# A two-layer decoder on one core: keys and values of the first cross attention made inside the Mamba loop, and value groups of its body issued together

## The chip, the cores and the metric

The kernel runs on one core of a Trainium2 chip. A core has five engines with instruction streams of their own: TensorE (PE; its weight loads are listed apart, as PEld), VectorE (DVE), ScalarE (ACT), GpSimd (POOL) and SyncE (SP, which here issues transfers). They meet through semaphores. The metric is the device time of one execution in microseconds; of several runs the median counts.

## The reference, cut to what matters

A batch of 8 sequences of 100 tokens, 128 wide, goes through two decoder layers, each with self mixing, cross attention to a context of 1444 tokens, and a feed-forward part, with a layer norm behind each of them. In layer 0 the self mixing is a Mamba scan in two directions over 256 inner channels and 16 states; the cross attention behind it has 16 heads of 8:

```python
def step(h, inp):
    dt_l, u_l, B_l, C_l = inp
    h = jnp.exp(dt_l[..., None] * A) * h + (dt_l * u_l)[..., None] * B_l[:, None, :]
    return (h, jnp.einsum('bdn,bn->bd', h, C_l))
...
q = heads(x @ Wq + bq); k = heads(ctx @ Wk + bk); v = heads(ctx @ Wv + bv)   # 16 heads of 8
y = concat(softmax(q @ k.T / sqrt(8)) @ v) @ Wo + bo
```

(The last two lines are put shortly.) The context is an input of the kernel and the same for both layers, so the keys and values of this attention do not depend on anything that the Mamba stage computes.

## The kernel before, in words

The activations stand transposed, features on partitions and the 800 tokens (T, two halves of HT = 400) in the free dimension. Each engine's program is written out by hand in its own order, one function per stage and engine (`pe_...`, `act_...`, `dve_...`, `pool_...`, `sp_...`); what one engine hands to another is counted by semaphores (`wait_ge`, `then_inc`). The change lies in two stages.

*The Mamba stage.* 64 units, each one direction, one half of the channels and one of the 16 states. In unit s POOL multiplies the input by the row of B (`input_of`, L453), which SyncE has broadcast from DRAM into one of four buffers (L503); ScalarE makes exp(dt A) into the banks of PSUM that the scan reads, one half after the other (`decay`, L382); VectorE scans both halves (L552) and weighs the states with C (L563), which TensorE has broadcast into PSUM from a row (`bcast_c`, L270); TensorE adds the weighed states of the unit before into y, in PSUM (`add_y`, L281). A scan follows the weighing of the unit before the last. Between units three delta projections are made (`spare_users`; TensorE L301, ScalarE L397 and L398), in two spare banks, 0 and 1. SyncE also loads weights and the first two contexts there.

*The first cross attention.* Scores are taken in bf16, in three parts per number: keys and queries are split in high, rest and rest of the rest, and the six products that matter are stacked in the contraction (96 rows, and a 97th with the row of maxima of the queries). So the keys of a batch are made (`pe_k`, L675), their high part and an f32 copy written by ScalarE (`act_kev`, L804 and L805), split by POOL (`pool_kcut`, L854 to L857), stored to DRAM (`k_parts`) and loaded again six times in stacked form (`sp_keys`, KST). A prologue does that for batches 0 and 1, splits the queries, and finds the maxima of batch 0. The body (`body`, once per batch; pairs of batches in a loop `Fori` of three turns and the last two batches behind it) goes over 12 key tiles of 128. In each stand four score groups (L759, heads in pairs, one of three PSUM banks each), ScalarE's exp of each (L827), and, for the tile before, two value groups (`pv`, L741: four f32 products with 32 columns of values and of the ones that give the denominators), one behind the second and one behind the fourth score group. In between TensorE makes scores of the next batch's high parts (`pe_max`, L706), one behind each score group of the first ten tiles (39 in all), into two banks, 3 and 4, of which VectorE takes the maxima (`dve_max`, L905). Keys of batch b + 2 and values of batch b + 1 (`pe_v`, L682; VectorE adds the bias, L895) are jobs in banks 6 and 7, and so are the row of maxima (`pe_mt`) and the denominators at the body's end (L783). SyncE's queue is worked off in order, so what stands behind a transfer or a wait in it starts later.

## Time and profile before

| | |
|---|---|
| median of three runs | 1150.68 us (1149.52 to 1154.80) |
| the profiled execution | 1146.67 us, its span 1144.90 us |
| mean granted TensorE clock | 0.942 of 2.4 GHz |
| busy share of the span | PE 85%, PEld 48%, DVE 65%, ACT 49%, POOL 43% |
| read from and written to DRAM | 68.43 MB, 10.00 MB |
| VectorE, scans L552 | 128, 977 ns each |
| ScalarE, decays L382 | 128, 594 ns each |
| TensorE, value passes L741 | 1536, 345 ns each, in groups of four or eight |
| TensorE, maxima L706 | 312, 398 ns each |
| VectorE, maxima L905 | 273, 653 ns each |

A mean of one matmul is the time from its start to its modelled end; since matmuls are pipelined, several in a row take less each. The share over the span says little here, since the stages have different limits: in the Mamba stage VectorE is busiest, in the attention TensorE.

### The profile page before, as it was taken

What the parts mean: (1) busy time and instruction counts of PE and PEld (TensorE: products, weight loads), DVE (VectorE), ACT (ScalarE), POOL (GpSimd) and SP (SyncE); (2) the same over time, 40 slices, a digit from 0 to 9 for tenths busy, and PEclk for the clock granted to TensorE, in tenths of its full rate; (3) what the DMA queues carried; (4) which work ended last, traced back from release to release, by engine and by line L of the source; (5) the groups of instructions that cost most, each with busy time, mean ns of one, the idle gap of its engine ahead of it and who ended that gap; (6) DMA issues with size and microseconds to landing.
All of it is one profiled execution on the core that took longest, in us unless ns stands there. A gap on an engine that the chain in (4) does not pass through costs nothing.

```text
span 1144.9 us, 18053 instructions
## 1 busy us (share of the span) xinstructions
PE 973.4 (85%) x5526; PEld 551.7 (48%) x5526; DVE 742.6 (65%) x1137; ACT 566.3 (49%) x1112; POOL 489.0 (43%) x336
## 2 busy tenths in 40 slices
PE   7566676665999799799997797899999999999876
PEld 3232333321544444444543454576667667666344
DVE  3689989969666566566811662686787678573252
ACT  3445444434566466466683574434434434434244
POOL 2596766533532332332100111076566657656001
PEclk9899999985999899899999899599999999999888
DMA  1364634208467737737712100201001000000010
GB/s 61 135 214 155 217 120 146 83 19 125 96 120 86 135 80 85 132 80 88 113 12 70 38 22 4 76 28 53 26 26 52 26 26 26 27 1 1 0 31 27
DMA packets 47941, 81.88 MB, mean 72 GB/s; under 512 B 13553, under 2 KB 27345, under 8 KB 47746
## 3 DMA queue, kind: packets, MB, share of 16 engines
q1 hardware_dynamic: 46722, 75.48, 29.3%
q10 hardware_dynamic: 1152, 5.50, 1.7%
q8 instruction: 44, 0.72, 0.3%
q14 instruction: 23, 0.19, 0.1%
HBM read 68.43 MB, written 10.00 MB: 69 GB/s over the span
## 4 chain that ended last, share of the span: by engine, by line
PE 55%; ACT 7%; DVE 7%; issue 6%; POOL 3%; ACTq 0%; POOLq 0%; DVEq 0%
PE ps L1396 8%; PE ps L1419 8%; PE ps L741 7%; PE ps L759 7%; PE ps L706 5%; PE ps L1363 4%; POOL arena L1508 3%; DVE arena L926 3%; PE ps L682 2%; PE ps L795 2%; PE ps L1134 2%; PE ps L675 2%; PE ps L1376 1%; PE ps L1437 1%; ACT arena L1236 1%
## 5 line engine op out<-in xcount | busy, mean ns | idle before, releaser
L1508 POOL TENSOR_TENSOR arena<-arena 128x800 f32<-128x800 f32 x96 | 182.6, 1902 | 133.7 <-ACT arena L1480 132.9
L827 ACT ACTIVATE arena<-ps 128x400 f32<-128x400 f32 (+1 forms) x384 | 172.4, 504 | 80.7 <-PE ps L759 78.1
L905 DVE TENSOR_REDUCE arena<-ps 128x1 f32<-128x512 f32 (+3 forms) x273 | 168.0, 653 | 54.9 <-PE ps L706 51.4
L1480 ACT ACTIVATE arena<-arena 128x400 f32<-128x400 f32 x192 | 100.4, 535 | 148.3 <-DVE arena L1536 148.1
L1536 DVE TENSOR_TENSOR arena<-ps,arena 128x400 f32<-128x400 f32 x192 | 106.6, 569 | 90.2 <-PE ps L1419 90.2
L1396 PE MATMUL ps<-arena 128*128 128x400 f32 (+1 forms) x384 | 151.7, 501 | 0.4 <-issue 0.4
L453 POOL TENSOR_TENSOR arena<-arena 128x800 f32<-128x800 f32 x63 | 119.0, 1893 | 50.2 <-DVE arena L552 44.2
L759 PE MATMUL ps<-arena 97*128 97x200 bf16 (+1 forms) x768 | 124.5, 254 | 16.0 <-issue 11.3
L706 PE MATMUL ps<-arena 128*128 128x512 bf16 (+3 forms) x312 | 121.5, 398 | 16.7 <-DVE arena L926 13.6
L552 DVE TENSOR_TENSOR_SCAN arena<-ps,arena 128x400 f32<-128x400 f32 x128 | 119.6, 977 | 18.6 <-ACT ps L382 8.6
L382 ACT ACTIVATE ps<-arena 128x396 f32<-128x396 f32 x128 | 75.2, 594 | 89.7 <-DVE arena L552 83.7
L854 POOL TENSOR_TENSOR arena<-arena 128x512 f32<-128x512 f32 (+1 forms) x24 | 26.8, 1116 | 189.2 <-ACT arena L805 164.7
L1518 DVE TENSOR_REDUCE arena<-ps 100x1 f32<-100x512 f32 (+1 forms) x168 | 105.2, 652 | 0.9
L741 PE MATMUL ps<-arena 128*32 128x200 f32 x1536 | 103.8, 345 | 0.1
L759 PEld LDWEIGHTS ps<-arena 97*128 97x128 bf16 (+1 forms) x768 | 59.7, 99 | 89.6 <-ACT arena L827 44.1
L281 PE MATMUL ps<-arena,weights_mamba 128*128 128x400 f32 x256 | 100.1, 515 | 0.0
L1363 PE MATMUL ps<-ctx_high,q_high 128*100 128x512 f32 (+1 forms) x192 | 90.5, 487 | 2.2 <-DVE q_low L1461 2.0
L270 PE MATMUL ps<-arena 128*128 128x400 bf16 x128 | 33.3, 342 | 68.2 <-DVE arena L563 64.6
L1396 PEld LDWEIGHTS ps<-arena 128*128 128x128 f32 (+1 forms) x384 | 71.4, 189 | 27.2 <-ACT arena L1480 4.6
L1419 PE MATMUL ps<-q_high,ctx_high 128*128 128x400 f32 x192 | 80.9, 422 | 0.2 <-DVE arena L1536 0.2
L1419 PE MATMUL ps<-q_low,ctx_high 128*128 128x400 f32 x192 | 67.2, 350 | 0.0
L1419 PE MATMUL ps<-q_high,ctx_low 128*128 128x400 f32 x192 | 67.0, 349 | 0.0
(205 smaller groups left out, 1426.2 us busy)
## 6 DMA issues: line engine op xcount, KB each, us to landing
arena<-b_rows SPq DMA_DIRECT2D x64, 400.0 KB, 3.5
arena<-k_parts SPq DMA_DIRECT2D x48, 361.0 KB, 13.2
k_parts<-arena SPq DMA_DIRECT2D x8, 1083.0 KB, 5.0
ctxT<-ctx_t SPq DMA_DIRECT2D x10, 722.0 KB, 4.2
arena<-ctx SPq DMA_DIRECT2D x8, 704.0 KB
ctxT<-ctx_t ACTq DMA_DIRECT2D x6, 722.0 KB, 4.9
weights_late<-pack_late SPq DMA_DIRECT2D x1, 1737.5 KB, 8.4
arena<-arena SPq DMA_DIRECT2D x16, 100.0 KB
```

The costliest lines, as they stand in the source:

```text
L453: nc.gpsimd.tensor_tensor(WIN[s % 3], DTU[d][h], BSB[s % BRING], ALU.mult).then_inc(win_ready, 1)
L552: nc.vector.tensor_tensor_scan(o, p, w, 0.0, ALU.mult, ALU.add).then_inc(scanned, 1)
L706: nc.tensor.matmul(PS[0:m, bank, 0:n], QM[u][:, t * 128:t * 128 + m], KH[u][:, at:at + n], start=True, stop=True).then_inc(mx_mm, 1)
L741: m = nc.tensor.matmul(PS[32 * j:32 * j + 32, 5, 2 * L * r:2 * L * (r + 1)], VA[u][:, kt, p, :], PT[kt % 2][:, p * 2 * L:(p + 1) * 2 * L], ...
L759: m = nc.tensor.matmul(PS[0:n, unit % 3, i * 2 * L:(i + 1) * 2 * L], KST[u][0:97, p, kt * 128:kt * 128 + n], QS[u][0:97, p * 2 * L:(p + 1) ...
L827: nc.scalar.activation(PT[kt % 2][0:n, g * HT:(g + 1) * HT], PS[0:n, unit % 3, 0:HT], ACT.Exp).then_inc(exp_done, 1)
L905: nc.vector.tensor_reduce(MX[0:m, t, c:c + 1], PS[0:m, 3 + unit % 2, 0:KC[c][1]], X_AXIS, ALU.max).then_inc(mx_read, 1)
L1363: nc.tensor.matmul(PS[0:L, bank, 0:n], QH5[u][:, h * L:(h + 1) * L], CTH[u][:, at:at + n], start=True, stop=True).then_inc(mx5_mm, 1)
L1396: m = nc.tensor.matmul(PS[:, 4 + g, 0:HT], CN[u][0:n, kt, :], PT5[kt % 2][0:n, g * HT:(g + 1) * HT], start=(kt == 0), stop=(kt == KT - 1))
L1419: m = nc.tensor.matmul(PS[0:n, unit % 2, 0:HT], k_[u][:, kt * 128:kt * 128 + n], q_[u][:, g * HT:(g + 1) * HT], start=(q_ is QH5 and k_ is ...
L1508: nc.gpsimd.tensor_tensor(DS[0:n, :], PT5[kt % 2][0:n, :], (ZERO if kt == 0 else DS)[0:n, :], ALU.add).then_inc(ds5, 1)
L1536: nc.vector.tensor_tensor(PT5[kt % 2][0:n, g * HT:(g + 1) * HT], PS[0:n, unit % 2, 0:HT], SHIFT5[u][0:n, g * HT:(g + 1) * HT], ALU.add).th ...
```

## The change

The keys and values of all eight batches are made inside the Mamba loop and kept in DRAM. From unit 8 on each batch has seven units. TensorE makes three key products and three value groups in the two spare banks; the split of the keys is done in PSUM: ScalarE writes the high part in bf16, TensorE adds the product of a negated identity with it to the same bank, which leaves the rest there, ScalarE writes that, and so once more. ScalarE writes the values into a stage of 17 columns for each pair of heads (16 and a column of ones); the bias of the values is folded into the bias of the output (BO2). SyncE loads the contexts, stores the keys in three parts (`k_parts`, now with a place for each batch) and the values (`v_rows`). The buffers for the weighed states become three instead of two.

In the attention the key and value jobs are gone from prologue and body on TensorE, ScalarE, VectorE and POOL; SyncE loads high parts (`load_kh`), stacked keys and values from DRAM. The score groups have four banks, 0, 1, 2 and 6, one for each of the four groups of a tile, instead of three in turn. Both value groups of a tile are issued behind the second score group of the next one, and have 17 columns instead of 32. In the prologue VectorE makes the blocked queries of batch 0 and POOL splits the queries, where it was the other way round.

Cut to its core (lines with --- say the stage and engine):

```diff
--- the Mamba stage: buffers, and the table of turns
-        PAD, BRING = NC - 1, 4
+        PAD, BRING, GRING = NC - 1, 4, 3
+        KPARTS = [k16(3 * S).rearrange("p (i n) -> p i n", i=3) for _ in range(2)]
+        NEGI = b16(128)
+        VSTAGE = f32(KT * 8 * 17)
+        VST = VSTAGE.rearrange("p (t g n) -> p t g n", t=KT, g=8)
+        KH = [b16(S) for _ in range(2)]
-        LATER = (((1, 0), 5, 11), ((1, 1), 18, 24), ((0, 1), 34, 40))
+        LATER = (((1, 0), 4, 10), ((1, 1), 21, 27), ((0, 1), 35, 41))
+        HOIST0, HOIST = 8, 7
+        K_TURN = {(0, 0): (0, 0), (1, 0): (0, 1), (2, 0): (0, 2), (3, 0): (1, 0), (4, 0): (1, 1), (5, 0): (1, 2), (1, 1): (2, 0), (2, 1): (2, 1), (3, 1): (2, 2)}
+        V_TURN = {(6, 0): 0, (4, 1): 1, (5, 1): 2}
--- TensorE, Mamba loop
+            def contexts(s):
+                b, r = hoist_turn(s)
+                for bank in range(2):
+                    if (r, bank) in K_TURN:
+                        c, step = K_TURN[r, bank]
+                        at, n = KC[c]
+                        if step == 0:
...
+                            m = nc.tensor.matmul(PS[:, SPARE_BANK + bank, 0:n], wts["l0_wk"], CT[b % 2][:, at:at + n], start=True, stop=True)
+                        else:
...
+                            nc.tensor.wait_ge(hk_ev, k_count(b, bank, r - 1, step - 1))
+                            m = nc.tensor.matmul(PS[:, SPARE_BANK + bank, 0:n], NEGI, KPARTS[b % 2][:, step - 1, at:at + n], start=False, stop=True, skip_group_check=True)
+                        m.then_inc(hk_mm, 1)
+                    if (r, bank) in V_TURN:
...
+                            m = nc.tensor.matmul(PS[0:n, SPARE_BANK + bank, i * 128:i * 128 + 128], CT[b % 2][:, at:at + n], wts["l0_wv"], start=(i == 0), stop=True, skip_group_check=True)
+                        m.then_inc(hv_mm, 1)
-                spare_users(s)
+                side_users(s)
+                contexts(s)
--- ScalarE, Mamba loop
             for s in range(UNITS1):
-                if s + 1 < UNITS1:
-                    for j in range(2):
+                for j in range(2):
+                    if s + 1 < UNITS1:
                         decay(s + 1, j)
-                spare_users(s)
+                    contexts(s, j)
+                side_users(s)
--- SyncE, Mamba loop (ahead of the unit's B row)
+                if s == 5:
+                    nc.sync.dma_start(packs["l0x"], a["pack_l0x"]).then_inc(ld["l0x"], 16)
+                    load_ctx(nc.sync, 0, 0)
...
+                if s >= HOIST0 + 2 * HOIST - 2 and r == HOIST - 2 and b + 1 < B:
+                    nc.sync.wait_ge(hv_mm, 3 * b)
+                    load_ctx(nc.sync, b + 1, (b + 1) % 2)
+                if s >= HOIST0 and r == 5 and b >= 1:
+                    store_k(b - 1)
+                if s >= HOIST0 and r == 6 and b >= 1:
+                    store_v(b - 1)
--- VectorE, Mamba loop
-                if s >= 2:
-                    nc.vector.wait_ge(y_added, s - 1)
+                if s >= GRING:
+                    nc.vector.wait_ge(y_added, s - GRING + 1)
--- attention, TensorE
-            for c in range(3):
-                pe_k(c, 0, *turn(c))
             nc.tensor.wait_ge(q_cut, 2)
             for unit in range(MAXU):
                 pe_max(unit, 0, 0, True)
-            pe_mt(0, *turn(3))
-            for c in range(3):
-                pe_v(c, 0, *turn(4 + c))
-            nc.tensor.wait_ge(ctx_ld[1], 16)
-            for c in range(3):
-                pe_k(c, 1, *turn(7 + c))
+            pe_mt(0, 0)
...
-                nc.tensor.wait_ge(exp_done, b * UNITS + (4 * kt + 2 * r + 2 + 3))
+                nc.tensor.wait_ge(exp_done, b * UNITS + (4 * kt + 2 * r + 2 + 4))
-                    m = nc.tensor.matmul(PS[32 * j:32 * j + 32, 5, 2 * L * r:2 * L * (r + 1)], VA[u][:, kt, p, :], PT[kt % 2][:, p * 2 * L:(p + 1) * 2 * L],
+                    m = nc.tensor.matmul(PS[32 * j:32 * j + 17, 5, 2 * L * r:2 * L * (r + 1)], VA[u][:, kt, p, :], PT[kt % 2][:, p * 2 * L:(p + 1) * 2 * L],
...
-                            m = nc.tensor.matmul(PS[0:n, unit % 3, i * 2 * L:(i + 1) * 2 * L], KST[u][0:97, p, kt * 128:kt * 128 + n], QS[u][0:97, p * 2 * L:(p + 1) * 2 * L],
+                            m = nc.tensor.matmul(PS[0:n, QK_BANKS[g], i * 2 * L:(i + 1) * 2 * L], KST[u][0:97, p, kt * 128:kt * 128 + n], QS[u][0:97, p * 2 * L:(p + 1) * 2 * L],
...
-                        if kt > 0 and g % 2 == 1:
-                            pv(b, u, kt - 1, g // 2)
-                    if more and kt in V_AT:
-                        pe_v(V_AT.index(kt), 1 - u, *job(f"V{V_AT.index(kt)}", b, more))
...
+                        if kt > 0 and g == 1:
+                            for r in range(2):
+                                pv(b, u, kt - 1, r)
--- attention, SyncE
             sp_queries(QS[0], qs_ld, 0)
-            sp_keys(0, 0)
-            sp_mrow(0, 0, turn(3))
             sp_keys(1, 1)
+            sp_values(1, 1)
+            sp_mrow(0, 0, 1)
...
+                if more == 2:
+                    nc.sync.wait_ge(mx_mm, b * MAXU + MAXU)
+                    load_kh(b + 2, u)
                 if more:
-                    sp_mrow(b + 1, 1 - u, job("M", b, more))
+                    sp_mrow(b + 1, 1 - u, b * 2 + 2)
                 if more == 2:
-                    sp_keys(b + 2, u, [(unit_done, b * UNITS + UNITS)])
+                    nc.sync.wait_ge(unit_done, b * UNITS + UNITS)
+                    sp_keys(b + 2, u)
+                    nc.sync.wait_ge(acc_free, b + 2)
+                    sp_values(b + 2, u)
```

On TensorE, in the body of the attention, over half a key tile and a little more, before (L759 is a score group, L706 a maximum, L741 a value group):

```order
L741 MATMUL ps<-arena 32x200 x4
L756 REGISTER_ALU
L759 MATMUL ps<-arena 128x200 x2
L704 REGISTER_ALU
L706 MATMUL ps<-arena 128x512
L756 REGISTER_ALU
L759 MATMUL ps<-arena 128x200 x2
L704 REGISTER_ALU
L706 MATMUL ps<-arena 128x420
L741 MATMUL ps<-arena 32x200 x4
```

and in the changed kernel, where L868 is a score group, L817 a maximum and L849 a value group:

```order
L865 REGISTER_ALU
L868 MATMUL ps<-arena 128x200 x2
L815 REGISTER_ALU
L817 MATMUL ps<-arena 128x512
L849 MATMUL ps<-arena 17x200 x4
L846 REGISTER_ALU
L849 MATMUL ps<-arena 17x200 x4
L865 REGISTER_ALU
L868 MATMUL ps<-arena 128x200 x2
L815 REGISTER_ALU
L817 MATMUL ps<-arena 128x512
```

The value group that stood behind the tile's fourth score group has moved ahead of the third, right behind the other.

On SyncE, at the start of the attention, before (L989 stores the split keys, L992 loads them stacked, L997 and L998 load the row of maxima):

```order
L1010 DMA q_parts<-arena 128x800 x3
L981 DMA arena<-q_parts 8x8x100 x12
L989 DMA k_parts<-arena 128x3x1444
L992 DMA arena<-k_parts 16x8x1444 x6
L997 DMA arena<-arena 1x12x128
L998 DMA arena<-arena 1x16x4
L989 DMA k_parts<-arena 128x3x1444
L992 DMA arena<-k_parts 16x8x1444 x6
```

and in the changed kernel (L1032 loads the keys stacked, L1036 the values, L1040 and L1041 the row of maxima):

```order
L1032 DMA arena<-k_parts 16x8x1444 x6
L1036 DMA arena<-v_rows 128x1632
L1054 DMA arena<-arena 1x8x1444 x2
L1057 DMA q_parts<-arena 128x800 x3
L1026 DMA arena<-q_parts 8x8x100 x12
L1032 DMA arena<-k_parts 16x8x1444 x6
L1036 DMA arena<-v_rows 128x1632
L1040 DMA arena<-arena 1x12x128
L1041 DMA arena<-arena 1x16x4
```

The stacked keys of batch 0 have moved ahead of the queries, and those of batch 1 ahead of the row of maxima.

On ScalarE, in the Mamba loop, where before each unit had `L382 ... x2`, there stand now for one and a half units of a batch (L448 is a decay of one half, L484 the eviction of a key product, L497 of a value group):

```order
L448 ACTIVATE ps<-arena 128x4x99
L484 ACTIVATE arena<-ps,weights_l0x 128x512
L448 ACTIVATE ps<-arena 128x4x99
L497 ACTIVATE arena<-ps 128x32x16
```

An eviction has come to stand between the decays of the two halves, and another behind them.

## Rows read from the trace of the kernel before

**Rows 1.** Busy time by stretch; columns: stretch, us, PE, PEld, DVE, ACT, POOL, clock, DMA, GB/s.

```profile
180.00:232.00 52.00, 33.15 (x108) 15.56 (x109) 50.23 (x57) 20.41 (x35) 29.88 (x16) 1.00 0.31 102
```

**Rows 2.** Timeline: a Mamba unit, the last weighing; start, us, engine, line, operation, tiles, [idle <-releaser].

```profile
110.48 0.96 DVE L563 TENSOR_TENSOR arena<-arena,ps 128x800 f32<-128x800 f32 x1
111.53 1.87 DVE L552 TENSOR_TENSOR_SCAN arena<-ps,arena 128x400 f32<-128x400 f32 x2
111.92 1.51 PE L281 MATMUL ps<-arena,weights_mamba 128*128 128x400 f32 x4
112.55 0.59 ACT L382 ACTIVATE ps<-arena 128x396 f32<-128x396 f32 x1 [1.36 <-DVE arena L552]
113.43 0.59 ACT L382 ACTIVATE ps<-arena 128x396 f32<-128x396 f32 x1 [0.28 <-DVE arena L552]
...
232.56 0.99 DVE L563 TENSOR_TENSOR arena<-arena,ps 128x800 f32<-128x800 f32 x1 [0.68 <-PE ps L270]
```

**Rows 3.** Timeline of a Mamba unit with a delta projection, ScalarE and VectorE.

```profile
101.31 0.59 ACT L397 ACTIVATE arena<-ps,weights_mamba 128x400 f32<-128x400 f32 x1 [3.14 <-PE ps L301]
...
103.01 1.87 DVE L552 TENSOR_TENSOR_SCAN arena<-ps,arena 128x400 f32<-128x400 f32 x2 [1.75 <-ACT ps L382]
```

**Rows 4.** Timeline of a key tile in the attention's body, TensorE and VectorE.

```profile
357.30 0.16 PEld L741 LDWEIGHTS ps<-arena 128*32 128x32 f32 x8 [0.30 <-ACT arena L827]
...
357.96 0.38 PE L706 MATMUL ps<-arena 128*128 128x512 bf16 x1
...
358.36 0.34 PE L706 MATMUL ps<-arena 128*128 128x420 bf16 x1
358.38 3.25 DVE L905 TENSOR_REDUCE arena<-ps 128x1 f32<-128x512 f32 x5 [0.28 <-PE ps L706]
...
358.63 0.55 PE L741 MATMUL ps<-arena 128*32 128x200 f32 x8
...
359.11 0.34 PE L759 MATMUL ps<-arena 97*128 97x200 bf16 x2
...
359.29 0.38 PE L706 MATMUL ps<-arena 128*128 128x512 bf16 x1
...
359.51 0.34 PE L759 MATMUL ps<-arena 97*128 97x200 bf16 x2
...
359.99 0.55 PE L741 MATMUL ps<-arena 128*32 128x200 f32 x8
```

**Rows 5.** Timeline, TensorE: a turn of the pair loop, and the denominators at bodies' ends.

```profile
375.82 0.26 PE L759 MATMUL ps<-arena 97*128 97x200 bf16 x1 [3.10 <-issue]
...
505.49 0.90 PE L783 MATMUL ps<-arena,weights_mamba 128*128 128x400 f32 x2
...
544.88 0.90 PE L783 MATMUL ps<-arena,weights_mamba 128*128 128x400 f32 x2
...
581.80 0.94 PE L783 MATMUL ps<-arena,weights_mamba 128*128 128x400 f32 x2 [0.70 <-DVE arena L972]
...
606.97 0.94 PE L783 MATMUL ps<-arena,weights_mamba 128*128 128x400 f32 x2 [0.70 <-DVE arena L972]
```

**Rows 6.** Timeline: a value group, a key product, and its eviction.

```profile
299.21 1.16 PE L682 MATMUL ps<-weights_l0x,ctxT 128*128 128x128 f32 x8
...
307.12 1.13 PE L675 MATMUL ps<-ctxT,weights_l0x 128*128 128x512 f32 x2
...
308.72 0.69 ACT L804 ACTIVATE arena<-ps,weights_l0x 128x512 bf16<-128x512 f32 x1 [1.85 <-PE ps L675]
```

**Rows 7.** A row of the DMA issues (KB, us to landing), and a stretch's busy time.

```profile
k_parts<-arena SPq DMA_DIRECT2D x8, 1083.0 KB, 5.0
...
57.00:58.00 1.00, 0.08 (x1) 0.00 (x0) 1.00 (x2) 0.71 (x2) 1.00 (x2) 1.00 1.03 420
```

**Rows 8.** Attention's prologue: a stretch's busy time, and the first score group.

```profile
283.00:285.00 2.00, 0.00 (x0) 0.00 (x0) 1.94 (x5) 0.06 (x1) 0.00 (x0) 0.50 1.06 123
...
293.31 0.34 PE L759 MATMUL ps<-arena 97*128 97x200 bf16 x2
```

More of the change, by code:

```diff
@@ L185, in build, with hoist_turn, side_bank, k_count @@
         SPARE_BANK, C_BANK, Y_BANK, DEC_BANK = 0, 2, 4, 6
-        LATER = (((1, 0), 5, 11), ((1, 1), 18, 24), ((0, 1), 34, 40))
+        LATER = (((1, 0), 4, 10), ((1, 1), 21, 27), ((0, 1), 35, 41))
+        HOIST0, HOIST = 8, 7
+        K_TURN = {(0, 0): (0, 0), (1, 0): (0, 1), (2, 0): (0, 2), (3, 0): (1, 0), (4, 0): (1, 1), (5, 0): (1, 2), (1, 1): (2, 0), (2, 1): (2, 1), (3, 1): (2, 2)}
+        V_TURN = {(6, 0): 0, (4, 1): 1, (5, 1): 2}
+        def hoist_turn(s):
+            return ((s - HOIST0) // HOIST, (s - HOIST0) % HOIST) if s >= HOIST0 else (0, -1)
+        def side_bank(at, j):
+            return j if at < HOIST0 else 1
+        def k_count(b, bank, turn, step):
+            order = [(r, bk) for r in range(HOIST) for bk in range(2) if (r, bk) in K_TURN]
+            return 9 * b + order.index((turn, bank)) + 1
+        def v_count(b, bank, turn):
+            order = [(r, bk) for r in range(HOIST) for bk in range(2) if (r, bk) in V_TURN]
+            return 3 * b + order.index((turn, bank)) + 1
         def unit1(s):
@@ L627, in build @@
         den_mm, rd_ready, accn_ready = sem("den_mm"), sem("rd_ready"), sem("accn_ready")
-        def job(name, b, more):
-            bank, turn = JOBS[more][name]
-            return bank, b * 4 + (PRO + 1 + turn)
-        def turn(n):
-            return n % 2, n // 2 + 1
         def rows(kt):
@@ L810, in act_xattn0 @@
                 nc.scalar.activation(half(QP[0], j), half(Q32, j), ACT.Copy).then_inc(q_hi, 1)
-            for c in range(3):
-                act_kev(c, 0, 0, *turn(c))
             for unit in range(MAXU):
@@ L826, in body @@
                         nc.scalar.wait_ge(unit_done, b * UNITS + unit + 1)
[L827 to L831 removed]
+                        nc.scalar.activation(PT[kt % 2][0:n, g * HT:(g + 1) * HT], PS[0:n, QK_BANKS[g], 0:HT], ACT.Exp).then_inc(exp_done, 1)
@@ L832, in body @@
                     if more and kt == M_AT:
-                        bank, free = job("M", b, more)
                         nc.scalar.wait_ge(mt_mm, b + 2)
                         nc.scalar.wait_ge(mrow_ld, b * 32 + 32)
-                        nc.scalar.activation(MB[0:TILES, :], PS[0:TILES, 6 + bank, 0:128], ACT.Copy).then_inc(job_free[bank], 1)
-                bank, free = job("D", b, more)
+                        nc.scalar.activation(MB[0:TILES, :], PS[0:TILES, JOB_BANK, 0:128], ACT.Copy).then_inc(job_free, 1)
@@ L838, in body @@
                 nc.scalar.wait_ge(den_mm, b + 1)
                 nc.scalar.wait_ge(accn_ready, b + 1)
-                nc.scalar.activation(RD, PS[:, 6 + bank, 0:HT], ACT.Ln).then_inc(job_free[bank], 1)
-                nc.scalar.wait_ge(job_free[bank], free + 1)
+                nc.scalar.activation(RD, PS[:, JOB_BANK, 0:HT], ACT.Ln).then_inc(job_free, 1)
+                nc.scalar.wait_ge(job_free, b * 2 + (3 if more else 2))
                 nc.scalar.activation(RD, RD, ACT.Exp, scale=-1.0).then_inc(rd_ready, 1)
@@ L880, in body @@
+            block_queries(nc.gpsimd, 1, 1)
             def body(b, u, more):
@@ L882, in body @@
                     nc.gpsimd.wait_ge(mx_mm, b * MAXU + MAXU)
-                    block_queries(b + 2, u)
-                    for c in range(3):
-                        pool_kcut(c, b + 2, u, *job(f"K{c}", b, more))
+                    block_queries(nc.gpsimd, b + 2, u)
                 nc.gpsimd.wait_ge(rd_ready, b + 1)
@@ L1003, in sp_xattn0 @@
         def sp_xattn0():
-            nc.sync.wait_ge(x_ready, 2)
+            nc.sync.wait_ge(op_done, 2)
+            nc.sync.wait_ge(kp_st, 16 * B)
+            nc.sync.wait_ge(v_st, 16 * B)
+            sp_keys(0, 0)
+            sp_values(0, 0)
             nc.sync.wait_ge(one_row, 1)
```

306 lines of the change are left out of this document (155 added, 151 removed).

## The prediction

> **What bounds the kernel now.** I read first how busy the engines are by stage, then the order of time inside one unit of two stages, then the ends of the attention's bodies, last the transfers. The change touches the Mamba loop (64 units, up to the last weighing, which ends at 232.56 + 0.99 = 233.55 [rows 2]) and the first cross attention behind it (to the last denominators' product, 606.97 [rows 5]).
>
> In the undisturbed part of the Mamba loop VectorE works 50.23 us of 52.00 [rows 1]: it is the bound, with two scans (1.87 us) and a weighing (0.96) per unit, 2.84 in all. TensorE has 33.15 us of work there, ScalarE 20.41. Inside a unit the order is [rows 2]: the weighing ends at 110.48 + 0.96 = 111.44; TensorE then broadcasts the next C and adds the weighed state to y (111.92, done at 113.43); ScalarE's decay for one half follows the scan of that half (112.55 after the scan that began at 111.53), the other half's comes 0.88 later. Slack is about 1.3 us on ScalarE, no more: where ScalarE waits for a product of TensorE ahead of its decays, VectorE pays at once. The trace has the case: the delta projection's Abs waits 3.14 us for L301, and the next scan starts 1.75 us late [rows 3].
>
> In the attention's body TensorE is always issuing, and the maxima hold it back a little. A half key tile (two score groups, two maxima, one value group of eight passes) takes 359.99 - 358.63 = 1.36 us, and two halves 359.99 - 357.30 = 2.69 [rows 4]. VectorE's five reductions in a row take 3.25, 0.65 each; so four maxima are 2.6 us of VectorE in 2.69, and VectorE is all but the bound there too. The maxima have two banks. From the denominators' starts: a body with key and value jobs 544.88 - 505.49 = 39.4 us, the seventh (values only) 581.80 - 544.88 = 36.9, the last (no jobs, no maxima) 606.97 - 581.80 = 25.2 [rows 5].
>
> **The change, part by part.** The sum is made against the profiled execution, 1146.67 us (span 1144.90 and 1.77 around it), which lies 0.35% under the median of 1150.68; differences are then put on the median.
>
> *Mamba loop, ScalarE.* Eight batches take seven units each, from unit 8 to the end. Per batch ScalarE gets nine key evictions (0.69 each [rows 6]) and three or four for the values, at most two per unit, one behind each decay: 2 x 0.59 + 2 x 0.69 = 2.56 of 2.84, so it fits by sum. By order it does not always. TensorE issues the jobs of a unit behind the y sums, ScalarE evicts the first of them between the decay of half 0 and that of half 1. With rows 2: product ready at 113.43 + 1.13 (a key product) = 114.56 or + 1.16 (a value group) [rows 6]; eviction hands over some 0.6 later, 115.2; decay 0.59, 115.8; the scan of the second half would have begun at 111.53 + 1.87 + 0.96 + 0.94 = 115.3. It is late by 0.5 us. A bank-0 turn is of that kind three times of seven (two key products, one value group); the other four are the bf16 products with the negated identity, ready at 113.43 + 0.38 (the time of a 512-column bf16 maximum in rows 4) and just in time. 3 x 0.5 x 8 = 12 us. Bounds: 0 if each wait is taken up by what follows, 14 if handing over takes the whole 0.69. I take 12, since rows 3 show such a wait passed on in full.
>
> *Mamba loop, TensorE.* Per batch three key products (about 1.0 of engine time), six negated ones (0.25), three value groups (1.0): 7.5 us on top of 7 x 1.7 = 11.9; 19.4 of 19.9. It just fits, and is worth nothing or the same 12 once more; I take 0. The third G buffer lets the y sums lag by a unit; it gives back nothing where VectorE is the bound.
>
> *Mamba loop, transfers.* SyncE's queue gets, ahead of the B rows that the scans need, the l0x weights and the first context together (1.24 MB at 420 GB/s [rows 7] is 2.9 us, at a place where the loop already waits for its B rows), and per batch one context, one K store and one V store, 722 + 1083 + 816 KB. In seven units that is 2.62 MB beside 2.8 MB of B rows, 272 GB/s against 420: it fits by sum. The first two K stores are waited for by SyncE before the next B row is issued, about 5.0 us each [rows 7]; four B buffers hide most of that. I take 3 + 3 = 6; bounds 3 and 14.
>
> *Prologue.* Gone from TensorE are three value groups and three key products, after which the first score stands at 293.31 [rows 8]. I cost this at nothing, since something else is late: the row of maxima (sp_mrow) is now issued behind sp_keys and sp_values of batch 1 on the same queue. One set of stacked keys is 2.17 MB, and at the 123 GB/s and full engines of 283 to 285 us it needs 17.6 us [rows 8]. Two sets, two value blocks of 2 us, the q parts and the stacked queries (which wait for a landing between) fill about 51 us from some 7 us after the loop's end: 233.5 + 7 + 51 = 291.5, against 293.3. I take 0; bounds -10 (the row does not queue: maxima end about 279, first score 283) and +3.
>
> *Body.* Off TensorE: the jobs. On it: nothing. But the order changes. After two maxima come two value groups, not one, and VectorE has no third maximum until they are through. The chain of one key tile is then: value groups 2 x 0.48 (358.63 to 359.11 each), score 0.18, maximum to reduction 0.42 (the maximum at 359.29 against its like), two reductions 2 x 0.65, and from there, by the maximum that waited for that bank, to the next value group 0.27 (358.63 less 358.36, the start of the half's second maximum): 3.13 us, say 3.1, all from rows 4. The fourth score bank does not enter it. So a key tile costs 3.1, also where no job stood and 2.69 was paid. A maximum takes 0.21 of TensorE (0.22 at 359.51 - 359.29 for 512 columns, fewer for every third), so a tile without maxima 2.69 - 4 x 0.21 = 1.85. A body, by estimates from these: the first tile, which has no value group yet, 2.2 (three reductions and the way to them), the second 3.0, seven at 3.1, the tenth, of three maxima, 2.9, and the last two with the tail 6.9 (25.2 less ten tiles of 1.85, and 0.2 as both groups now stand behind the second score): 36.7. Against 39.4 that is -2.7 for six bodies, 0 for the seventh, +0.2 for the last: -16; I take -14, as tails add up. Bounds: -41 if 2.69 holds in every tile, -4 if the chain is 3.3.
>
> *The passes of 17 columns.* The eight weight loads of a value group take 0.16 us and begin with the first of its passes, which take 0.55 [rows 4]; I cost narrower ones at nothing. The Trainium skill ("TensorE: Matmul & The Clock Gate", section "LDWEIGHTS (loading the stationary operand)") says that a load's time goes with its columns; by it half of 0.16 would go, 0.08 x 24 x 8 = 15 us at the very most.
>
> *Turn of the pair loop.* The two returns cost 3.10 us of issue at 375.82 and more behind it [rows 5]. The stacked keys' load now starts right there instead of after a store. Bounds 0 and +4; I take +2.
>
> Sum: 12 + 6 + 0 - 14 + 2 = +6 us, 1152.7 in the profiled execution's terms, 1157 on the median.
>
> **Rivals.**
> 1. The maxima do not starve. For it: reductions and scores overlap well in rows 4, and the jobs' banks are free. Against it: the wait for the bank is in the code, two banks stay two, and VectorE has 0.09 us to spare in a tile. Then six bodies come to 33 (39.4 less 6.4), the seventh to 33: -41 in place of -14, and the total is -21: 1130.
> 2. What the loop hides. ScalarE's lateness is absorbed (0 to 3 in place of 12): total about -4, 1147 to 1151, no difference that can be told. For it: ScalarE is busy only 20.41 of 52 us [rows 1]. Against it: rows 3.
> 3. The burst. On the slower side beyond the forecast: context, K store and V store, 2.62 MB, stand ahead of two B rows in a row once per batch. At 420 GB/s that is 6.2 us, and four buffers give some 8.5 less a landing of 3.5; at 300 GB/s it is 8.7, and each of seven bursts costs 3 us more. From about 350 GB/s on down it decides: +20 more, 1177.
>
> **How the numbers follow.** A measurement of this kernel can tell about 0.5%, 5.75 us. Forecast (1151 to 1164) 0.37; rival 1 (1120 to 1142) 0.29; rival 2 0.25; rival 3 0.09. Faster: rival 1 and a little of rival 2, 0.32; same: most of rival 2 and the near edge of the forecast, 0.29; slower: the rest, 0.39. Range 1129 to 1176; the forecast's own is 1151 to 1164.
>
> **What would show it.** Step by step: in the Mamba loop, scans waiting for L448 (decay) by about half a microsecond in the units with a key or value product in bank 0, and VectorE's last weighing some 18 us later; a prologue that ends with the first score waiting for the row of maxima while the queue still carries stacked keys; in the bodies TensorE waiting for the reductions at the second maximum of each tile, starts of value groups 3.1 us apart, a body of 37 us. Wrong it is if the tiles keep 2.7 us, if the loop's end moves by under 10 or over 27 us, or if the first score comes 8 us earlier after the loop than now.

## The result and the profile after

The changed kernel takes 1136.43 us in the median of four runs (1128.52 to 1139.31), the kernel before 1150.81 beside it: the ratio is 0.984, its 95% interval 0.980 to 0.987. It is faster by 1.6%, where a slowdown of 0.5% was forecast. The profiled execution took 1138.49 us, its span 1136.7. The table below goes by the two profiled executions, which differ by 8.2 us, while the medians differ by 14.4: the one before lies below its median, the one after above it.

| stretch (us) | before | after | difference | forecast |
|---|---|---|---|---|
| from the span's start to the end of the Mamba loop | 233.55 | 256.89 | +23.3 | +18 |
| from there to the first score | 59.76 | 59.33 | -0.4 | 0 |
| eight bodies, without what the third and fifth take beyond the others | 298.1 | 274.0 | -24.1 | -14 |
| turn of the pair loop: what the third and fifth body take more | 15.5 | 1.0 | -14.5 | +2 |
| from the last denominators to the end | 537.9 | 545.5 | +7.6 | 0 |
| span | 1144.9 | 1136.7 | -8.2 | +6 |

The marks are those of [rows 2, 5, 8]. In the timeline of the changed kernel they are the last weighing (L699), the first score group (L868), and the denominators (L884) of the second to the eighth body (us from the start, duration, engine, line, operation, tiles, [idle before it <- what ended that]):

```profile
255.90 0.99 DVE L699 TENSOR_TENSOR arena<-arena,ps 128x800 f32<-128x800 f32 x1 [0.85 <-PE ps L302]
...
316.22 0.51 PE L868 MATMUL ps<-arena 97*128 97x200 bf16 x2 [11.55 <-DMA arena<-arena]
...
388.19 0.93 PE L884 MATMUL ps<-arena,weights_mamba 128*128 128x400 f32 x2 [0.78 <-DVE arena L1017]
...
389.32 0.34 PE L868 MATMUL ps<-arena 97*128 97x200 bf16 x2 [0.20 <-issue]
...
424.20 0.93 PE L884 MATMUL ps<-arena,weights_mamba 128*128 128x400 f32 x2 [0.77 <-DVE arena L1017]
...
459.68 0.93 PE L884 MATMUL ps<-arena,weights_mamba 128*128 128x400 f32 x2 [0.77 <-DVE arena L1017]
...
495.61 0.93 PE L884 MATMUL ps<-arena,weights_mamba 128*128 128x400 f32 x2 [0.77 <-DVE arena L1017]
...
531.10 0.93 PE L884 MATMUL ps<-arena,weights_mamba 128*128 128x400 f32 x2 [0.77 <-DVE arena L1017]
...
566.51 0.94 PE L884 MATMUL ps<-arena,weights_mamba 128*128 128x400 f32 x2 [0.70 <-DVE arena L1017]
...
591.22 0.94 PE L884 MATMUL ps<-arena,weights_mamba 128*128 128x400 f32 x2 [0.70 <-DVE arena L1017]
```

A body is 35.5 us (531.10 - 495.61), the seventh 35.4, the last 24.7; in [rows 5] they were 39.4, 36.9 and 25.2. The row at 389.32 answers to the one at 375.82 in [rows 5]: it is the first score behind a turn of the pair loop, and TensorE now stands 0.20 us ahead of it, not 3.10. What the turn costs shows in the bodies behind it. The denominators of the second to the fourth body in the kernel before (the fifth is at 505.49 in [rows 5]):

```profile
371.81 0.90 PE L783 MATMUL ps<-arena,weights_mamba 128*128 128x400 f32 x2
...
419.02 0.90 PE L783 MATMUL ps<-arena,weights_mamba 128*128 128x400 f32 x2
...
458.41 0.90 PE L783 MATMUL ps<-arena,weights_mamba 128*128 128x400 f32 x2
```

The third and fifth body, each the first of a pair, take 47.2 and 47.1 us there, the fourth 39.4; in the changed kernel they take 36.0 and 35.9, the fourth 35.5. The row at 316.22 shows what the first score waits for: 11.55 us, for a transfer.

In the Mamba loop the waits of the scans (L688) grew. The waits of the changed kernel from 36 to 257 us (engine and line, what it waited for: us in all, times, the longest):

```profile
DVE arena L688 <- ACT ps L448: 18.2, 21, 3.5
DVE arena L688 <- POOL arena L562: 17.1, 8, 5.4
...
POOL arena L562 <- DMA arena<-b_rows: 49.1, 10, 10.1
```

and of the kernel before, from 36 to 234 us:

```profile
DVE arena L552 <- ACT ps L382: 8.6, 5, 2.9
...
DVE arena L552 <- POOL arena L453: 5.2, 3, 2.4
...
POOL arena L453 <- DMA arena<-b_rows: 2.9, 1, 2.9
```

So 9.6 us of the 23.3 came by the decays and 11.9 by GpSimd, which itself waited 49.1 us for rows of B, against 2.9.

The key tile of the body, between starts of its two value groups, in the timeline of the changed kernel's sixth body:

```profile
499.77 0.87 PE L849 MATMUL ps<-arena 128*17 128x200 f32 x16
500.58 0.35 PE L868 MATMUL ps<-arena 97*128 97x200 bf16 x2
...
501.18 2.47 DVE L956 TENSOR_REDUCE arena<-ps 128x1 f32<-128x512 f32 x4 [0.65 <-PE ps L817]
...
501.93 0.35 PE L817 MATMUL ps<-arena 128*128 128x420 bf16 x1 [0.22 <-DVE arena L956]
...
502.85 0.88 PE L849 MATMUL ps<-arena 128*17 128x200 f32 x16
...
505.83 0.88 PE L849 MATMUL ps<-arena 128*17 128x200 f32 x16
...
508.73 0.88 PE L849 MATMUL ps<-arena 128*17 128x200 f32 x16
```

Tiles are 3.08, 2.98 and 2.90 us long, against the 2.69 of [rows 4]: VectorE stands 0.65 us for want of a maximum, and then TensorE 0.22 for VectorE.

The last stretch has the same instructions in both kernels. Its busy time, before and then after (stretch, us, PE, PEld, DVE, ACT, POOL, granted clock, DMA share, GB/s):

```profile
607.00:1144.90 537.90, 482.61 (x2162) 319.42 (x2162) 318.46 (x536) 237.79 (x443) 228.60 (x150) 0.93 0.10 30
```

```profile
591.20:1136.70 545.50, 488.72 (x2162) 322.85 (x2162) 318.39 (x536) 237.72 (x443) 228.50 (x150) 0.92 0.10 29
```

The counts agree, and only TensorE's time and clock differ. In the profiles of the experiments below it takes between 537.1 us (the kernel before without its loop) and 546.8 (the changed kernel with 32 columns), and 537.9 or 545.1 in two that differ from the changed kernel in the Mamba loop alone. The 7.6 us are not put down to the change here; whether some of them belong to it stays open.

### The profile page after: what moved, and what is told of

Same layout as the page of the kernel before. It is cut to its first block, busy times and chain, and to the rows that moved or that the text cites. A ratio compares the mean times of both kernels' runs of the same rounds, so it can differ in the third digit from the quotient of the medians.

```text
span 1136.7 us, 18132 instructions
## 1 busy us (share of the span) xinstructions
PE 975.0 (86%) x5538; PEld 567.0 (50%) x5582; DVE 720.2 (63%) x1105; ACT 590.5 (52%) x1168; POOL 408.9 (36%) x263
## 4 chain that ended last, share of the span: by engine, by line
PE 48%; DVE 12%; issue 7%; ACT 6%; POOL 3%; DMA 1%; another core or an unknown queue 1%; ACTq 0%; DVEq 0%; POOLq 0%; SPq 0%
PE ps L1449 8%; PE ps L1472 8%; PE ps L817 7%; PE ps L849 5%; DVE arena L956 5%; PE ps L1416 3%; POOL arena L1561 3%; PE ps L868 3%; DVE arena L977 3%; PE ps L896 3%; PE ps L1187 2%; PE ps L1490 2%; ACT arena L1289 1%; PE ps L1429 1%; PE ps L1179 1%
## 5 line engine op out<-in xcount | busy, mean ns | idle before, releaser
L956 DVE TENSOR_REDUCE arena<-ps 128x1 f32<-128x512 f32 (+3 forms) x273 | 165.1, 653 | 61.8 <-PE ps L817 55.8
L688 DVE TENSOR_TENSOR_SCAN arena<-ps,arena 128x400 f32<-128x400 f32 x128 | 121.6, 981 | 40.1 <-ACT ps L448 18.2
L562 POOL TENSOR_TENSOR arena<-arena 128x800 f32<-128x800 f32 x63 | 118.3, 1894 | 73.9 <-DMA arena<-b_rows 49.1
L868 PE MATMUL ps<-arena 97*128 97x200 bf16 (+1 forms) x768 | 119.9, 252 | 16.7 <-DMA arena<-arena 11.6
L817 PE MATMUL ps<-arena 128*128 128x512 bf16 (+3 forms) x276 | 108.0, 401 | 26.4 <-DVE arena L956 11.5
L949 POOL TENSOR_TENSOR arena<-arena 128x400 f32 (+1 forms) x8 | 8.3, 1035 | 269.8 <-ACT arena L924 269.8
L868 PEld LDWEIGHTS ps<-arena 97*128 97x128 bf16 (+1 forms) x768 | 64.5, 98 | 68.2 <-issue 39.5
L448 ACT ACTIVATE ps<-arena 128x396 f32<-128x396 f32 x128 | 75.0, 591 | 30.5 <-DVE arena L688 21.4
L849 PE MATMUL ps<-arena 128*17 128x200 f32 x1536 | 87.6, 336 | 2.8 <-ACT arena L915 2.7
L817 PEld LDWEIGHTS ps<-arena 128*128 128x128 bf16 (+1 forms) x312 | 30.6, 99 | 75.1 <-DVE arena L956 47.4
```

The lines of the kernel that those rows point to most:

```text
L562: nc.gpsimd.tensor_tensor(WIN[s % 3], DTU[d][h], BSB[s % BRING], ALU.mult).then_inc(win_ready, 1)
L688: nc.vector.tensor_tensor_scan(o, p, w, 0.0, ALU.mult, ALU.add).then_inc(scanned, 1)
L817: nc.tensor.matmul(PS[0:m, bank, 0:n], QM[u][:, t * 128:t * 128 + m], KH[u][:, at:at + n], start=True, stop=True).then_inc(mx_mm, 1)
L849: m = nc.tensor.matmul(PS[32 * j:32 * j + 17, 5, 2 * L * r:2 * L * (r + 1)], VA[u][:, kt, p, :], PT[kt % 2][:, p * 2 * L:(p + 1) * 2 * L], ...
L868: m = nc.tensor.matmul(PS[0:n, QK_BANKS[g], i * 2 * L:(i + 1) * 2 * L], KST[u][0:97, p, kt * 128:kt * 128 + n], QS[u][0:97, p * 2 * L:(p + ...
L956: nc.vector.tensor_reduce(MX[0:m, t, c:c + 1], PS[0:m, 3 + unit % 2, 0:KC[c][1]], X_AXIS, ALU.max).then_inc(mx_read, 1)
```

## Experiments

Each ran with the kernel before beside it; the ratio is to that, with its 95% interval. Theories: A, the turn of the pair loop made TensorE wait for code that was fetched again, and the shorter loop does without; C, two banks starve the maxima; E and G, loads that are waited for, and late products, are what the Mamba loop lost.

**The turn of the pair loop.** The loop written out, in the kernel before and in the changed one:

```diff
-            with engine.Fori(0, B // 2 - 1) as pair:
-                for u in range(2):
-                    body(pair * 2 + u, u, 2)
+            for b in range(B - 2):
+                body(b, b % 2, 2)
```

> The kernel before, with the three turns of the attention's pair loop written out one after the other, nothing else. Theory A (the jump back costs: TensorE's code is fetched anew there, and its clock falls in the gap): the third and fifth body, 47.2 and 47.1 us before, come to 39.4 like the others, some 15 us less in all, about 1135. Rival B (the start of a pair waits for the key jobs and their store, which the change has taken away): both stay at 47, the time at 1150.

> The changed kernel with the pair loop written out. Theory A: its turns have next to no gap left (bodies of 36.0 and 35.9 beside 35.5), so at most 1 us less. Rival B the same. If it is over 5 us faster, the turns still cost something that the bodies' lengths hide.

The kernel before without its loop took 1136.17 us (0.987, 0.981 to 0.992), as little as the changed kernel. Its denominators, second to fifth body:

```profile
370.59 0.90 PE L782 MATMUL ps<-arena,weights_mamba 128*128 128x400 f32 x2
...
409.75 0.90 PE L782 MATMUL ps<-arena,weights_mamba 128*128 128x400 f32 x2
...
448.90 0.90 PE L782 MATMUL ps<-arena,weights_mamba 128*128 128x400 f32 x2
...
488.06 0.90 PE L782 MATMUL ps<-arena,weights_mamba 128*128 128x400 f32 x2
```

The third to the fifth body are 39.2 us each; the 47 is gone, and with it rival B, since key jobs and stores are all still there. The changed kernel without its loop took 1132.39 (0.982, 0.975 to 0.989), too near to the changed kernel to tell; its third and fifth bodies are 35.5 and 35.4.

What is fetched shows in the queues' part of the profile (queue, kind: packets, MB, share of 16 engines). The profile does not name the engine of an instruction queue; that q8 carries TensorE's code is read from the last run of this part, where nothing but TensorE's products was lengthened and q8's packets came back. The kernel before, from 421 to 508 us, which is one turn:

```profile
q1 hardware_dynamic: 4368, 6.97, 53.0%
...
q8 instruction: 9, 0.15, 0.8%
```

The changed kernel from 390 to 531 us, nearly two turns, has one queue only:

```profile
q1 hardware_dynamic: 8172, 14.00, 68.0%
```

Nine instruction packets of 16 KB come in this turn of the loop before and as many in the next, none in the changed one once its first turn is done. Around the jump of the kernel before (371.8 to 378.5 us) the queues show

```profile
q1 hardware_dynamic: 179, 0.52, 20.0%
q8 instruction: 2, 0.03, 2.0%
```

so TensorE stands while two packets come, and other transfers leave the queues mostly idle. Written out, six bodies fetch

```profile
q8 instruction: 18, 0.29, 0.6%
```

in the kernel before (294 to 528 us) and

```profile
q8 instruction: 15, 0.25, 0.5%
```

in the changed one (316 to 530): a pair of bodies is 6 packets of code there and 5 here. (Written out, it lacks the loop's register arithmetic: TensorE has 1653 records in a turn of the loop before, some 200 of them without a counterpart.) To see whether length decides, the changed loop was made longer, first a little (each product for the maxima in two halves), then much (each score product in two halves too):

```diff
-            nc.tensor.matmul(PS[0:m, bank, 0:n], QM[u][:, t * 128:t * 128 + m], KH[u][:, at:at + n], start=True, stop=True).then_inc(mx_mm, 1)
...
+                for i in range(2):
+                    w = n // 2
+                    mm = nc.tensor.matmul(PS[0:m, bank, i * w:(i + 1) * w], QM[u][:, t * 128:t * 128 + m], KH[u][:, at + i * w:at + (i + 1) * w], start=(i == 0), stop=True, skip_group_check=True)
+                mm.then_inc(mx_mm, 1)
```

> The changed kernel with each product for the maxima in the pair loop and behind it issued as two halves of its columns into the same bank: TensorE has then 738 products (each with its weight load) per turn of the pair loop, where it has 660 in the changed kernel and 720 in the one before. Theory A (the length of the loop's code decides): instruction packets come in each turn again, none in the changed kernel between 390 and 531 us, and bodies three and five are longer by some 6 to 8 us than two, four and six; the other bodies grow by what the added products cost, some 2 to 4 us each. Rival B: bodies three and five stay within 1 us of the others, as in the changed kernel.

> The changed kernel with the products for the maxima in two halves and those for the scores in four quarters (100 columns each): 930 products per turn of the pair loop on TensorE, against 660 in the changed kernel, 738 in the run before this and 720 in the kernel before. Theory A (code that does not fit is fetched anew in each turn; where the limit lies depends on where the loop begins in its blocks, so that 738 could still fit): 16 KB instruction packets in all three turns, and a third and fifth body at least 5 us longer than the second of its pair. Rival B (no such limit; the gap in the kernel before came from something else): again no packet between the first turn's end and the loop's.

The first took 1138.08 us (0.987, 0.982 to 0.992) and missed what theory A expected: no packet between 390 and 531 us, bodies of 36.0 and 36.0 at the turns beside 35.6. Its second body is 42.3 us long, with a stop of 5.16 us in the first turn, where code is fetched in any case. The second took 1198.1 us in its one run, most of it for the added products, and showed the turn again. Its denominators of the second to the fifth body, and the instruction packets from 395 to 640 us:

```profile
395.85 0.93 PE L891 MATMUL ps<-arena,weights_mamba 128*128 128x400 f32 x2 [0.77 <-DVE arena L1024]
...
449.14 0.93 PE L891 MATMUL ps<-arena,weights_mamba 128*128 128x400 f32 x2 [0.77 <-DVE arena L1024]
...
491.81 0.93 PE L891 MATMUL ps<-arena,weights_mamba 128*128 128x400 f32 x2 [0.77 <-DVE arena L1024]
...
544.45 0.93 PE L891 MATMUL ps<-arena,weights_mamba 128*128 128x400 f32 x2 [0.77 <-DVE arena L1024]
...
q8 instruction: 25, 0.41, 0.8%
```

The third and fifth bodies take 53.3 and 52.6 us, the fourth 42.7. So the mechanism stands: a loop whose code does not stay is fetched in each turn and TensorE waits. What decides whether it stays is open. The count of products does not give the limit: 738 a turn stayed, 720 in the kernel before did not. Nor does the count of all of TensorE's records in a turn (products, weight loads, register arithmetic and the rest): 1676 in the run that stayed, 1653 in the kernel before, 1520 in the changed kernel, 2060 in the longest loop. So it is not shown that the changed loop stays because it is shorter. Where a loop begins within its packets may decide between such near lengths; that was not tried.

**The body.** One run gave bank 6 to the maxima, which leaves the score groups three banks in turn; the other set the value groups apart:

```diff
-            bank = FIRST_BANKS[unit % 5] if first else 3 + unit % 2
+            bank = FIRST_BANKS[unit % 5] if first else MAX_BANKS[unit % 3]
...
--- the other
-                        if kt > 0 and g == 1:
-                            for r in range(2):
-                                pv(b, u, kt - 1, r)
+                        if kt > 0 and g % 2 == 1:
+                            pv(b, u, kt - 1, g // 2)
```

> The changed kernel with bank 6 given to the maxima (three banks) and the score groups back at three; both value groups still behind the second score group. Theory C (two banks starve VectorE of maxima while two value groups pass): a key tile falls from 3.02 to about 2.7 us, 8 tiles x 0.3 x 7 bodies = 17 us less than the changed kernel. Rival D (the tile's length comes from the scores, exp and value groups, not from the maxima's banks): 3.0 stays, no difference, or some us more for want of the fourth score bank.

> The changed kernel with the value groups apart again, one behind the second and one behind the fourth score group; four score banks, two for the maxima. Theory C: a key tile of about 2.7 us, 17 us less than the changed kernel, as in the run with three banks for the maxima. Rival D: 3.0 stays and the time too.

Three banks took 1115.79 us (0.967, 0.961 to 0.973). In the timeline of its fifth body:

```profile
452.35 6.70 DVE L956 TENSOR_REDUCE arena<-ps 128x1 f32<-128x512 f32 x11 [1.89 <-PE ps L817]
...
454.48 0.87 PE L849 MATMUL ps<-arena 128*17 128x200 f32 x16
...
456.95 0.87 PE L849 MATMUL ps<-arena 128*17 128x200 f32 x16
...
459.43 0.88 PE L849 MATMUL ps<-arena 128*17 128x200 f32 x16
```

VectorE does at least eleven reductions without a pause, and a tile is 2.47 us, four times 0.61: VectorE's own work is now the bound. Groups apart took 1126.53 (0.977, 0.971 to 0.983); tiles are 2.70 us by the starts of their value groups, bodies 33.5. The gain was 10 us in the median and not 17, and the bodies together are 10.4 shorter: 2.0 each, not 2.4, while the second grew to 37.6. Rival D falls in both for the tiles with maxima. The want of the fourth score bank shows all the same where there are no maxima: in the last body of the run with three banks for them a tile takes 2.02 us, not 1.80, and the body 28.2, not 24.7.

**The Mamba loop.** First SyncE's loads, then TensorE's order:

```diff
-            if b < 2:
-                nc.sync.wait_ge(kp_st, 16 * b + 16)
-                load_kh(b, b)
+                if s >= HOIST0 and r == 1 and b in (2, 3):
+                    nc.sync.wait_ge(kp_st, 16 * (b - 1))
+                    load_kh(b - 2, b - 2)
...
-                if s == 5:
-                    nc.sync.dma_start(packs["l0x"], a["pack_l0x"]).then_inc(ld["l0x"], 16)
-                    load_ctx(nc.sync, 0, 0)
--- the other
-                    for j in range(2):
-                        add_y(s - 1, j)
-                side_users(s)
                 contexts(s)
+                if s > 0:
+                    for j in range(2):
+                        add_y(s - 1, j)
+                side_users(s)
```

(The two loads of unit 5 now stand ahead of the loop.)

> The changed kernel with two things moved on SyncE in the Mamba loop: the l0x weights and the first context are loaded ahead of the loop instead of at unit 5, and the high parts of the first two batches' keys are loaded again two batches' turns later instead of right behind their store, so that no landing is waited for ahead of a B row. Theory E (the 12 us that the scans wait longer for GpSimd in the changed kernel, 17.1 against 5.2, come from these two places, not from the sum of the transfers): the loop ends some 10 us earlier, the time is about 1126. Rival F (the stores and contexts crowd the queue throughout): 3 us at most.

> The changed kernel with TensorE's key products and value groups ahead of the sums into y in each Mamba unit instead of behind them. Theory G (scans wait for a decay because ScalarE stands at an eviction whose product comes late; 18.2 us of waits for the decay, 8.6 before): the product is ready some 1.5 us earlier, about 9 us of these waits go, the time is about 1128. Rival H (the evictions themselves are too much for ScalarE, or the y sums then come late and hold up the weighing): no difference, or slower.

The loads took 1117.83 us (0.970, 0.965 to 0.975); the loop ends at 242.94, 14.0 earlier. (The median is 18.6 less than the changed kernel's; in the profiled execution the last stretch is shorter too, 537.9 against 545.5, which the edit does not touch.) Its scans wait for GpSimd as before the change (5.2), for the decays about as in the changed kernel:

```profile
DVE arena L687 <- ACT ps L448: 16.6, 22, 3.6
DVE arena L687 <- POOL arena L562: 5.0, 3, 2.2
```

Theory E holds; GpSimd still waits 39.5 us for rows of B there, but scans wait no longer for GpSimd than before the change. Products first took 1133.16 (0.983, 0.977 to 0.988), no difference to the changed kernel:

```profile
DVE arena L689 <- ACT ps L449: 22.5, 9, 4.1
...
ACT arena L467 <- PE ps L339: 27.3, 6, 5.7
```

Waits fell from 21 to 9 in number, but grew: the edit had left the delta projection (L339) behind the sums, and ScalarE stood 27.3 us for it, 14.8 in the changed kernel. So the run decided nothing on G until the projection was moved as well, below.

**The narrow passes.**

```diff
-                    m = nc.tensor.matmul(PS[32 * j:32 * j + 17, 5, 2 * L * r:2 * L * (r + 1)], VA[u][:, kt, p, :], PT[kt % 2][:, p * 2 * L:(p + 1) * 2 * L],
+                    w = 32 if kt < KT - 1 or p < 7 else 17
+                    at = 17 * (8 * kt + p)
+                    m = nc.tensor.matmul(PS[32 * j:32 * j + w, 5, 2 * L * r:2 * L * (r + 1)], VFLAT[u][:, at:at + w], PT[kt % 2][:, p * 2 * L:(p + 1) * 2 * L],
```

> The changed kernel with value passes of 32 columns again: each takes the 17 columns of its heads and the 15 that follow in memory, whose sums land on rows that nothing reads. As the prediction has it (narrower passes cost nothing less): no difference, a tile without maxima stays at 1.80 us. Rival I (a pass's length goes with its columns, by weight loads of 97 ns at 17 and 109 ns at 32 columns): 96 x 2 x 0.012 = 2.3 us per body at most if the loads were on the path, so up to 18 us slower.

It took 1132.43 us (0.982, 0.976 to 0.987) and bodies of 35.6 against 35.5. Columns cost nothing that can be told. The Trainium skill ("TensorE: Matmul & The Clock Gate", section "LDWEIGHTS (loading the stationary operand)") says that a load's time goes with its columns. By that the step from 32 to 17 would nearly halve it; in these two runs a load takes 109 and 96 ns in the mean, so here the measurement decides, and of the 12 to 13 ns hardly any reaches the path.

**Together.** The edits of the run with three banks and of the run with moved loads in one kernel; in the second also the delta projections and the key and value products ahead of the sums; in the third also

```diff
+            sp_mrow(0, 0, 1)
             sp_keys(1, 1)
             sp_values(1, 1)
-            sp_mrow(0, 0, 1)
```

> The changed kernel with three banks for the maxima and with the loads moved, both as in the runs that did one of them alone. If the two gains add up: 20.6 and 18.6 us less than the changed kernel, 1097. Rival (one covers the other): above 1105.

> As the run with both, and on TensorE in the Mamba loop the delta projections and the key and value products all ahead of the sums into y. Theory G: the waits for the decay (16.6 us with the loads moved) fall to about 7, the time to 1088. Rival H (y sums come late, or ScalarE has too much to do): 1097 as without it.

> As the run with three banks, moved loads and products first, and on SyncE at the start of the attention the row of maxima (two transfers) ahead of the stacked keys and values of batch 1 instead of behind them. Theory J (the first score waits for that row behind transfers in the queue, as the prediction had it; 12.5 us of TensorE's waiting there): the row lands some 2 us after its issue, the first score comes 8 to 9 us earlier, the time is about 1086. Rival K (something else is late at the same point, or the second batch's keys, loaded later, hold up the second body): 3 us at most, or the second body grows by what the first score gains.

Banks and loads took 1097.61 us (0.954, 0.948 to 0.960): the two gains add. With all products ahead of the sums it was 1094.41 (0.948, 0.942 to 0.954), 3 us less in the median, where the intervals overlap, and not the 1088 of theory G; the loop ends at 234.52, 7.2 us earlier than without, and the decays' waits are

```profile
DVE arena L688 <- ACT ps L449: 6.6, 8, 2.0
```

where the kernel before had 8.6. What theory G says of the waits holds: with all keys and values made in it, the loop ends within 1 us of where it did before. With the row of maxima ahead the time was 1087.44 (0.944, 0.939 to 0.948), the least of all. The first score comes 50.1 us after the loop, not 59.6, as theory J has it, but the first body grew from 31.5 to 38.2:

```profile
280.40 0.51 PE L868 MATMUL ps<-arena 97*128 97x200 bf16 x2 [3.09 <-DMA arena<-arena]
...
302.18 0.35 PE L868 MATMUL ps<-arena 97*128 97x200 bf16 x1 [4.02 <-issue]
```

The wait for the row fell to 3.09 us; a stop of 4.02 stands in the body while the second batch's keys and values fill the DMA engines (busy 0.98 of that time), and an instruction packet (299.69 to 300.93) falls into it. So rival K took back two thirds of that gain, by another hand than the one it named. The two together leave about 3 us for this edit; the median fell by 7.0, and in the profiled executions the loop ended 4.2 us earlier and the last stretch was 5.4 shorter, both of which the edit leaves alone. That the time comes so near to theory J's 1086 is partly luck.

## Why the prediction was wrong

The sign was wrong, and the step that failed most is *the turn of the pair loop*. The prediction took the 3.10 us of [rows 5] as the price of a return, the same with any body, added 2 for the stacked keys, and counted all six bodies of the loop at 39.4. It was the price of fetching code that had not stayed, 7.8 us a turn with the slow stretch behind it, and the changed loop does not pay it: -14.5 where +2 was put down, 16.5 us off. The second miss, 10 us in the body (below), would alone have turned the forecast's +6 into a gain as well. The second stop of the turn, inside a score group where nothing is waited for, and the busy time behind it, with the clock lower for a while (columns as above):

```profile
378.52 0.33 PE L759 MATMUL ps<-arena 97*128 97x200 bf16 x1 [2.44 <-issue]
...
378.50:385.10 6.60, 6.58 (x34) 4.19 (x34) 4.32 (x7) 3.03 (x6) 1.49 (x1) 0.56 0.64 178
```

The changed kernel behind the same turn:

```profile
389.30:396.00 6.70, 5.76 (x49) 3.05 (x54) 5.28 (x9) 5.30 (x12) 3.87 (x2) 1.00 1.04 117
```

0.56 is mostly the lower level, 1.2 GHz; TensorE had stood still for 3.10 and 2.44 us just ahead of it. The Trainium skill ("Runtime: NRT & Kernel Launch", section "Instruction fetch mechanics") names the thing: code comes in blocks of 16 KiB, and a taken branch to a block outside the window that is held then waits for its transfer. The traces agree on the block (nine packets are 0.15 MB) and on the wait (3.10 and 2.44 us). By the same section TensorE holds 128 KiB of code, eight such blocks. The loop before, six blocks where it was written out and about seven with its register arithmetic (an estimate by its records), fetched nine per turn all the same; here the measurement decides.

The other steps, in order:

- *Mamba loop, ScalarE, +12*: 9.6 by the waits for decays, and the moved products gave 7.2 back. The mechanism was named rightly, its pattern was not: a batch's turns cost 0.17 to 0.56 us once or twice, in one case 1.03, some 4 us in all where 3 x 0.5 x 8 = 12 was put down. The other 14 of the 18.2 us stand in or just behind the units of the projections, which came to share a bank and the order with them and cost 8.6 before; so that 9.6 comes near to 12 is luck. A wait of each kind, in the timeline of the changed kernel:

```profile
174.04 0.99 DVE L688 TENSOR_TENSOR_SCAN arena<-ps,arena 128x400 f32<-128x400 f32 x1 [2.00 <-ACT ps L448]
...
217.87 0.99 DVE L688 TENSOR_TENSOR_SCAN arena<-ps,arena 128x400 f32<-128x400 f32 x1 [0.56 <-ACT ps L448]
```

- *Mamba loop, transfers, +6*: 11.9, within the bounds of 3 and 14. The places were the two that the prediction named: at unit 5 the scan's wait for GpSimd grew from 2.02 to 5.39 us, 3.4 where 3 was put down, and behind the first two K stores such waits came to 8.1, where 3 was put down. Moving both gave 14.0 back. The rival of the burst did not come: the stores and contexts of the later batches cost the scans next to nothing.
- *Prologue, 0*: -0.4, for the reason given, the row of maxima behind the queue; its bound of -10 for a row that does not queue was met by the last run, 9.5.
- *Body, -14*: -24.1. The chain was right, and both ways of breaking it shorten the tile, but the sum came to 3.13 us and the tiles to 2.99. The term that was mis-sized is the value groups: 2 x 0.48 was taken from groups that stand alone, and the two together need 0.81 to the next score (499.77 to 500.58), which makes the sum 2.98. With the rounding to 3.1 that is 0.11 x 8 tiles x 7 bodies, 6 of the 10 us missed; the rest lies in the bodies' first and last tiles, which were estimates.
- *Narrow passes, 0*: confirmed, 0.1 us a body in the run with 32 columns.
- Rival 1 had the total of the bodies (-41, measured -38.7 with the turn) by a cause that was absent: the maxima did starve. That 1136 lies within the range of 1129 to 1176, in the part that rival 1 had put there, is luck.

## What to carry to other kernels

An "issue" gap at the first instruction behind a loop's jump is worth checking against the instruction packets of that window: if they come in each turn, writing the loop out is worth trying first; here that alone gave as much as the whole change (1136.2 and 1136.4 us). When work is moved into a stage with one bound engine, ask for each added instruction what it stands in front of; here the work itself cost that stage about 1 us, and its places some 22. A buffer count that suffices for one order of work is to be counted again when the order changes.

## What the hardware showed beyond that

In the first turn of the loop, where code must be loaded in any case, TensorE can stop too. Stops with an instruction packet in or just ahead of each stand in the second body while 2.2 MB of stacked keys are loaded: 1.25 us in the changed kernel, 4.22 with three banks for the maxima, 5.16 with halved maxima (bodies of 36.4, 38.3 and 42.3 us, beside 35.5, 31.2 and 35.6). The load beside the fetch does not suffice as the cause: the changed kernel written out fetches its code beside the same load (DMA share 0.93 from 368 to 372 us) and has no such stop; its second body takes 35.4 us. What else is needed stays open.
